# A two-block kernel in Strassen form: the next group's adapter gathers, the last pair's splits and one copy are put elsewhere

## The diff under test

The next group's first two B blocks are gathered ahead of its A rows and split at down's steps 0 and 1 (7 and 29 before). A rows go to low_raw's two buffers in turn, with a semaphore each, and are split at steps 13, 21, 29, 37 (3, 15, 28, 42 before). In the last pair, down's second and third blocks are split before the last silu operations, and the pair's hidden sums move into down, behind the split of the fourth block. The first copy of a group (s1) comes ahead of ScalarE's last two z blocks, and VectorE's last four.

```diff
@@ -70,13 +70,13 @@
 XT_STEPS = (8, 9, 10, 11, 26, 30, 31, 33)
-AT_STEPS = (3, 15, 28, 42)
-BG_STEPS = (7, 29)
+AT_STEPS = (13, 21, 29, 37)
+BG_STEPS = (0, 1)
 T4_STEP = 12
 R21_STEPS, R12_STEPS = (22, 24), (23, 25)
 R22_STEPS, C22_STEPS = (32, 34), (35, 36)
-C11_STEPS, C21_STEPS = (37, 38), (43, 44)
+C11_STEPS, C21_STEPS = (38, 39), (43, 44)
 AT_SLOTS = (25, 26, 28, 30)
@@ -299,7 +299,7 @@
         idx_step = sem("row_index_step")
         idx_ready = sem("row_indices")
-        a_in = sem("adapter_a_in")
+        a_in = [sem(f"adapter_a{n}_in") for n in range(2)]
         a_first_in = [sem(f"first_adapter_a_in{n}") for n in range(UNITS)]
         b_in = [sem(f"adapter_b_in{n}") for n in range(2)]
@@ -399,7 +399,7 @@
         def b_home(g, u):
-            return (0, 1, 0, 1)[u] if g == 0 else (1, 1, 1, 0)[u]
+            return u % 2
         def b_count(g, u):
@@ -709,14 +709,14 @@
             def gather_a(g, u):
-                if g:
-                    wait(pool, at_split, 4 * g + u)
+                if g and u >= 2:
+                    pool.wait_ge(at_split, UNITS * g + u - 1)
                 for s in range(8):
                     sample = GS * g + 8 * u + s
-                    dst = a_first[:, u, s] if g == 0 else low_raw[0][:, s * KD * RANK1:(s + 1) * KD * RANK1]
+                    dst = a_first[:, u, s] if g == 0 else low_raw[u % 2][:, s * KD * RANK1:(s + 1) * KD * RANK1]
                     pool.indirect_dma_start(dst, None, t["lora_a"],
                                             bass.IndirectOffsetOnAxis(ap=ia_u[:, sample:sample + 1], axis=0)
-                                            ).then_inc(a_in if g else a_first_in[u], 16)
+                                            ).then_inc(a_in[u % 2] if g else a_first_in[u], 16)
             def gather_b(g, u):
@@ -742,17 +742,16 @@
                 if g == 1:
                     pool.wait_ge(dw_split, 3 * PAIRS)
+                gather_b(g, 0)
+                gather_b(g, 1)
+                pool.wait_ge(bg_split, UNITS * g + 1)
                 gather_a(g, 0)
-                gather_b(g, 0)
-                gather_a(g, 1)
-                pool.wait_ge(bg_split, UNITS * g + 1)
-                gather_b(g, 1)
-                gather_a(g, 2)
                 pool.wait_ge(bg_split, UNITS * g + 2)
-                gather_b(g, 2)
-                gather_a(g, 3)
-                pool.wait_ge(at_split, UNITS * g + 4)
-                gather_b(g, 3)
+                for u in range(1, UNITS):
+                    gather_a(g, u)
+                for u in (2, 3):
+                    pool.wait_ge(at_split, UNITS * g + u + 1)
+                    gather_b(g, u)
         @block_.scalar
@@ -814,8 +813,8 @@
             def at_high(g, u):
                 if g:
-                    act.wait_ge(a_in, 128 * (UNITS * (g - 1) + u + 1))
-                    src = low_raw[0][:].rearrange("p (s k r) -> p k s r", k=KD, r=RANK1)
+                    act.wait_ge(a_in[u % 2], 128 * (2 * (g - 1) + u // 2 + 1))
+                    src = low_raw[u % 2][:].rearrange("p (s k r) -> p k s r", k=KD, r=RANK1)
                 else:
                     act.wait_ge(a_first_in[u], 128)
@@ -876,6 +875,8 @@
                 act.wait_ge(b_in[b_home(g, u)], 16 * b_count(g, u))
                 wait(act, z_full, 8 * g + (4 if u >= 2 else 0))
+                if (g, u) == (1, 0):
+                    act.wait_ge(dw_out, 80 * PAIRS)
                 high(bg_r[:, u % 2, 0], low_raw[b_home(g, u)][:]).then_inc(bg_hi, 1)
@@ -928,7 +929,12 @@
                 z_copy(g, 1, 2)
                 z_copy(g, 1, 3)
-                for n in range(6, len(ZORD)):
+                for n in range(6, 12):
+                    z_high(g, n)
+                act.wait_ge(prod_done, 14 * PAIRS * g + 2)
+                act.wait_ge(z_split, 14 * g + 10)
+                act.activation(s1[:], BA[:], ACT.Copy).then_inc(s1_made, 1)
+                for n in range(12, len(ZORD)):
                     z_high(g, n)
@@ -963,11 +969,10 @@
                 q = TILES * g + PRODS * p
                 last = p == PAIRS - 1
-                act.wait_ge(prod_done, 14 * n + 2)
-                act.wait_ge(z_split, 14 * (g + 1))
-                wait(act, mul_done, 4 * n - 1)
-                act.activation(s1[:], BA[:], ACT.Copy).then_inc(s1_made, 1)
                 if p:
+                    act.wait_ge(prod_done, 14 * n + 2)
+                    act.wait_ge(mul_done, 4 * n - 1)
+                    act.activation(s1[:], BA[:], ACT.Copy).then_inc(s1_made, 1)
                     w_high(q + 3)
                     w_high(q + 4)
@@ -988,16 +993,15 @@
                     plain_high(p)
                     combined_high(p)
+                if last:
+                    act_high(g, 1)
+                    act_high(g, 2)
                 act.wait_ge(c21_made, n + 1)
                 act.activation(s1[:, 0], s1[:, 0], ACT.Silu).then_inc(silu_done, 1)
-                if last:
-                    act_high(g, 1)
                 if not last:
                     w_high(q + 9)
                 act.wait_ge(c12_made, n + 1)
                 act.activation(u2[:, 0], u2[:, 0], ACT.Silu).then_inc(silu_done, 1)
-                if last:
-                    act_high(g, 2)
             def down(g):
@@ -1251,7 +1255,7 @@
             def at_low(g, u):
                 dve.wait_ge(at_hi, UNITS * g + u + 1)
-                src = (low_raw[0][:].rearrange("p (s k r) -> p k s r", k=KD, r=RANK1) if g else
+                src = (low_raw[u % 2][:].rearrange("p (s k r) -> p k s r", k=KD, r=RANK1) if g else
                        a_first[:, u].rearrange("p s (k r) -> p k s r", k=KD))
                 low(at_r[g % 2][:, u, 1].rearrange("p k (s r) -> p k s r", r=RANK1), src,
@@ -1438,6 +1442,8 @@
                 dve.wait_ge(prod_done, 14 * n + 6)
                 dve.wait_ge(s1_made, n + 1)
+                if p == 0:
+                    dve.wait_ge(z_split, 14 * (g + 1))
                 wait(dve, mul_done, 4 * n)
                 dve.tensor_tensor(u2[:], s1[:], BB[:], ALU.add).then_inc(u2_made, 1)
@@ -1463,6 +1469,7 @@
                 if last:
                     act_low(g, 1)
+                    act_low(g, 2)
                 dve.wait_ge(prod_done, 14 * n + 14)
                 dve.wait_ge(c21_made, n + 1)
@@ -1470,14 +1477,15 @@
                     w_low(q + 9)
                 multiply(g, p, 3, 4, u2[:, 0], u2[:, 1])
-                hidden_sums(g, p)
-                if last:
-                    act_low(g, 2)
+                if not last:
+                    hidden_sums(g, p)
             def down(g):
...
                     if i + 3 < STEPS:
                         act_low(g, i + 3)
+                    if i == 0:
+                        hidden_sums(g, PAIRS - 1)
                     if i < PAIRS:
                         n = PAIRS * g + i
```

## The computation

```python
def _L1_cond_ref(x, adapter_ids, base_weight, base_bias, lora_A_w, lora_B_w):
    result = jnp.einsum('bsd,od->bso', x, base_weight) + base_bias
    A = lora_A_w[adapter_ids]          # one adapter per sample, rank 16
    Bw = lora_B_w[adapter_ids]
    h = jnp.einsum('bsd,brd->bsr', x, A)
    return result + jnp.einsum('bsr,bor->bso', h, Bw)

def _L1_ffn_ref(x, ...):               # weights are w * (su @ sv), hidden width 1792
    a = _anemll_linear(x, gate_w, gate_su, gate_sv)
    b = _anemll_linear(x, up_w, up_su, up_sv)
    return _anemll_linear(jax.nn.silu(a) * b, down_w, down_su, down_sv)

x = x + _L0_ffn_ref(_L0_cond_ref(x, ...), ...)
x = x + _L1_ffn_ref(_L1_cond_ref(x, itok_B_6_15, ...), ...)
```

## Baseline

| | before |
|---|---|
| time, median of 3 runs | 1263.0 us |
| profiled execution | 1261.47 us |
| its span | 1259.6 us |
| TensorE (PE) busy | 1184.5 us (94%) |
| VectorE (DVE) busy | 930.1 us (74%) |
| ScalarE (ACT) busy | 503.4 us (40%) |
| GpSimd (POOL) busy | 217.6 us (17%) |
| mean granted clock of TensorE, share of full | 0.989 |

### Its profile

One profiled execution on the slowest core, in us unless ns is written; L12 is line 12 of the kernel. 1 busy time (PEld: TensorE's weight loads), 2 busy tenths in 40 slices (PEclk: granted clock), 3 DMA queues, 4 the chain that ended last, 5 costly groups with the idle time before them and its releaser, 6 DMA issues. The chain is left out here.

```text
span 1259.6 us, 15414 instructions
## 1 busy us (share of the span) xinstructions
PE 1184.5 (94%) x5664; PEld 991.3 (79%) x5664; DVE 930.1 (74%) x1475; ACT 503.4 (40%) x873; POOL 217.6 (17%) x221
## 2 busy tenths in 40 slices
PE   0889999999989999999999999999999999999997
PEld 0678888887778878887888778878887888888786
DVE  8776765764889999738777885677778838777875
ACT  1322222243544445535333452533335525343343
POOL 5044237100000035411000232200003500000000
PEclk9889999999999999999999999999999999999999
DMA  8667877763267678523333684133348631333563
GB/s 290 206 197 239 252 244 235 265 225 129 92 226 250 211 266 319 178 75 88 101 92 115 225 299 163 34 101 92 101 136 283 218 124 52 97 88 107 192 233 126
DMA packets 120110, 219.41 MB, mean 174 GB/s; under 512 B 11234, under 2 KB 61538, under 8 KB 114275
## 3 DMA queue, kind: packets, MB, share of 16 engines
q1 hardware_dynamic: 114658, 210.02, 51.3%
q0 software_dynamic: 5376, 8.40, 2.0%
HBM read 172.08 MB, written 46.30 MB: 173 GB/s over the span
## 5 line engine op out<-in xcount | busy, mean ns | idle before, releaser
L717 POOL DMA_INDIRECT low_raw<-in_lora_a,ia_u x96 | 102.6, 1069 | 556.3 <-DVE at_r L1027 311.2
L1546 PE MATMUL bank_a<-z_r,w_r 128*128 128x512 f32 x672 | 161.9, 390 | 4.6 <-ACT s L969 4.6
L1546 PE MATMUL bank_d<-z_r,w_r 128*128 128x512 f32 x672 | 161.5, 389 | 3.0 <-DVE u L1468 3.0
L1546 PE MATMUL bank_c<-z_r,w_r 128*128 128x512 f32 x672 | 161.8, 390 | 1.0 <-DVE u L1449 1.0
L1546 PEld LDWEIGHTS bank_a<-z_r,w_r 128*128 128x128 f32 x672 | 125.6, 188 | 31.9 <-issue 6.2
L1546 PEld LDWEIGHTS bank_d<-z_r,w_r 128*128 128x128 f32 x672 | 126.1, 188 | 29.6 <-issue 3.4
L1546 PEld LDWEIGHTS bank_c<-z_r,w_r 128*128 128x128 f32 x672 | 125.9, 188 | 28.4 <-issue 2.2
L1027 DVE TENSOR_TENSOR w_r<-w_r 128x512 fp32r<-128x512 f32 x196 | 131.1, 686 | 0.9 <-ACT w_r L760 0.9
L760 ACT ACTIVATE act_r<-act 128x512 fp32r<-128x512 f32 x140 | 86.7, 628 | 75.6 <-PE bank_a L1546 29.8
L1027 DVE TENSOR_TENSOR act_r<-act,act_r 128x512 fp32r<-128x512 f32 x140 | 96.1, 689 | 26.0 <-ACT act_r L760 24.8
L760 ACT ACTIVATE w_r<-w_r 128x512 fp32r<-128x512 f32 x196 | 110.9, 620 | 4.5 <-DMA w_r<-gate_up_scratch 4.5
(11 more groups left out here) (247 smaller groups left out, 1935.6 us busy)
## 6 DMA issues: line engine op xcount, KB each, us to landing
w_r<-gate_up_scratch SPq DMA_DIRECT2D x84, 512.0 KB, 3.7
wdn<-down_split_scratch SPq DMA_DIRECT2D x28, 1024.0 KB, 5.7
wdn<-down_split_scratch SPq DMA_DIRECT2D x28, 768.0 KB, 5.4
toep<-kernel_scratch SPq DMA_DIRECT2D x32, 512.0 KB, 4.3
xa<-in_x_t SPq DMA_DIRECT2D x8, 1024.0 KB, 9.5
x_scratch<-x1t SPq DMA_DIRECT2D x8, 1024.0 KB, 6.5
res<-x_scratch SPq DMA_DIRECT2D x8, 1024.0 KB, 5.6
out_x<-res SPq DMA_DIRECT2D x8, 1024.0 KB, 5.0
```

The lines of the kernel that those rows point to most:

```text
L717: pool.indirect_dma_start(dst, None, t["lora_a"], bass.IndirectOffsetOnAxis(ap=ia_u[:, sample:sample + 1], axis=0)).then_inc(a_in if g els ...
L1546: last = pe.matmul(out, wk[a], xk[b], start=start and n == 0, stop=stop and n == total - 1, skip_group_check=more)
```

## On the chip

New time over old: 0.988, so faster.

| | before | after |
|---|---|---|
| median | 1262.51 us (4 runs) | 1247.97 us (4 runs, 1246.51 to 1250.22) |
| ratio, 95% interval | | 0.988 (0.9863 to 0.9897) |
| span of the profiled execution | 1259.6 us | 1248.4 us |
| PE busy | 1184.5 us | 1181.8 us |

What follows compares the result with a forecast made beforehand. Behind the front stage TensorE was taken to bound the kernel, so only its waits (21.7 us) could be won: 4.5 + 1.5 + 1 = 7 us off 1263.0, so 1256 us, stated as 1256.5 us, range 1251.5 to 1261.

Steps and rivals of the forecast that it cites:

- The opening of down: Start of down, 9.9 us in four waits: with blocks two and three split ahead, about 4.5 us won in all.
- The A rows: In down, the second A split's late gather, bank_b's 1.8 us: earlier gather into its own buffer wins 1.5 us.
- The first copy: Bank_a's 3.5 us in three groups: copy runs in ScalarE's idle time, next bank waits instead, 1 us won.
- The way to the slower side: At step 13 ScalarE reaches the first A block before its rows, holding splits some 4 us: 1268 us; slower 0.06.

## Looking back

### Why the prediction was too small

It named the right direction and the main places, but passed one wait over; its range (1251.5 to 1261 us) lay above the measured 1247.97 us.

*The main cause of the 14.5 us.* TensorE's waits inside down went away: down of four groups took 285.8 us before and 274.1 after. The waits had two sources, and most of the gain came only when both were removed. A rows landed after ScalarE came to them, and the split of down's third block stood behind sums and products. With the gathers' part alone (B rows first, two buffers for the A rows, other split steps) the kernel gained 2.4 us (1259.18 us), with the last pair's part alone (second and third block split early, hidden sums moved into down) it lost 13 us (1274.84 us), with both it gained 12.4 us (1249.08 us), all by the ratios; the whole change, with the copy, gained 14.5 us.

*The opening of down: 4.5 us forecast, 5.5 measured.* The forecast was that with the second and third blocks split early the first four steps run through and the fifth waits about 1.5 us in three groups, 0.5 us in the last. From the second group on the mechanism holds: there the fifth step's split was forecast 1.1 us late, and the trace shows 1.10 us; with the slowed steps behind it the opening lost 1.8 us in groups 2 and 3 and 0.75 us in the last. But the sum came so near by two errors that partly cancel. In the first group VectorE's last sum came later against down, and its opening gained 0.3 us in place of 0.9. In the third group the clock gave 1.6 us that were not in the forecast: before, it had stood at half at the opening wait (kernel before; length, busy us and count of PE, PEld, DVE, ACT and POOL, PEclk, DMA share, GB/s), and after it did not.

```profile
948.00:951.40 3.40, 3.40 (x9) 2.64 (x10) 2.51 (x5) 0.63 (x1) 0.00 (x0) 0.54 1.04 358
```

*The A rows: 1.5 us forecast, 6.0 measured. This is the step that failed.* The step was: the second A split of a group waits for its rows, and an earlier gather into a buffer of its own ends that wait. It counted only the 1.8 us that TensorE waited in bank b. The same view of waits held 2.5 us in bank d for act_r, which the prediction passed over. They were the same wait once more: the fourth A block of three groups, gathered behind the third B block, landed 2.0 to 2.3 us after ScalarE had come to it. With the second and fourth A split merely put 3 and 4 steps later both waits vanished (a new one came at the 33rd step), without any work taken from VectorE. The prediction had also sized bank b's wait by the idle time alone; with the slowed start of the next matmuls the wait at the 20th step cost 2.7 us over three groups and the one at the 47th 3.3 us. With 6.0 us in this place its sum would have been 11.5 us, which only reaches the edge of its range; the opening gave 1.0 us more than forecast, and some 1.9 us lie in none of its three terms.

*The first copy: 1 us forecast, about 0.8 us measured.* With the copy moved alone the unit stages and pairs of groups 2 to 4 became 0.8 us shorter; the whole change shortened them by 1.1. The wait was passed on to the next bank, as forecast: in the whole change bank a's 3.5 us became bank c's 2.5 us. Alone, the copy gave 1259.12 us, more by the ratio (0.997) than these rows explain.

*The way to the slower side,* ScalarE coming to the first A block too early, did not occur in the whole change: none of ScalarE's twelve A splits waited, the first of the second group at 724.17 us among them. But the mechanism is real. In the kernel with the last pair's part alone ScalarE waited 7.37 us for rows, and TensorE 6 us, in each of three groups. What the prediction lacked was a reason why rows would be late: there the first gather took 4.76 us, 1.15 before, while VectorE's queue had no pause. In the whole change, whose gathers start at down's opening, the longest took 1.43 us.

*What stays open.* The medians differ by 14.5 us and the two profiled executions by 11.2; 12.7 us are found in down and in the unit stages and pairs of groups 2 to 4. In the profiled executions the kernel after lost 2.5 us of them in the front stage and the first group's pairs and won 0.9 us behind the last matmul. Where the rest of the 14.5 us lies in the executions without a trace is not shown; halved clocks, which differ from run to run, are a likely place.

### What to carry to other kernels

When a queue is in order, a split that waits for a DMA holds everything behind it: list each such point and compare landing with arrival, the last one too, and count every row of the view of waits that has the same releaser. Judge parts of a change together where one makes an engine denser and the other frees the transfers that the engine needs; here one part alone lost 13 us and was worth 10 us beside the other (0.9981 to 0.9902). Behind a single buffer, moving the use later moves the next fill too: with two A splits 3 and 4 steps later the wait came back at the 33rd step, while with two buffers and earlier gathers no A split waited.

### What the runs showed of the hardware that was not expected

*GpSimd's indirect DMAs can be held up by an unbroken VectorE queue.* Of the 96 A gathers into low_raw in the kernel after, the longest took 1.43 us; with the last pair's part alone it was 4.77 us (view of the tile low_raw: count, ns min/median/max, first and last start), first the kernel after, then that one:

```profile
L717 POOL DMA_INDIRECT low_raw<-in_lora_a,ia_u x96: 940/945/1429, 472.5 to 985.8; - x96
```

```profile
L717 POOL DMA_INDIRECT low_raw<-in_lora_a,ia_u x96: 940/978/4766, 453.3 to 1018.6; - x96
```

In that kernel twelve gathers took 2.1 to 4.8 us. Nine of them ended only once VectorE's starts, 0.60 us apart until then, had come 0.66 us or more apart; for the three of 2.77 us the pace slackened by 0.01 to 0.02 us only. With seven of VectorE's operations in each down (the differences t1) left out of that kernel, the first gather of the second group took 1.46 us at the same DMA traffic (390 GB/s against 387). The Trainium skill, page "SBUF — State Buffer", section "Who interferes with whom", states that a VectorE instruction with two SBUF inputs contends with a GpSimd instruction that reads SBUF. The trace agrees for the gather of 4.76 us in the second group: it reads its row index from SBUF, and it was held over seven VectorE operations in a row that had both inputs in SBUF. Not every gather beside such a queue was held, and the kernel before had held ones too, six of 2.16 us at its third A blocks. Its second group shows one of each, the first of them at the same pace of VectorE (0.60 us):

```profile
713.33 1.15 POOL L717 DMA_INDIRECT low_raw<-in_lora_a,ia_u  x1 [141.13 <-DVE at_r L1027]
...
753.34 2.16 POOL L717 DMA_INDIRECT low_raw<-in_lora_a,ia_u  x1 [0.30 <-issue]
```

What decides between the two was not tried.

*The clock of TensorE fell at waits of 2.4 to 6 us, but not at each.* In the kernel with the gathers alone it stood at half (1.2 of 2.4 GHz) behind the 2.36 us wait in three groups; in the kernel before behind one of three such waits, and not behind its waits of 3.03 and 2.85 us in the first group. In the profiled execution after, it fell at a wait of 3.65 us in the first group (TensorE: length, busy us and count, PEclk, DMA share, GB/s):

```profile
349.00:356.00 7.00, 5.09 (x12) 0.52 0.93 327
```

The 5.09 busy us of that window would have taken about half at the full clock, so the fall cost some 2.5 us; this execution was the longest of the four. So a wait's price here is its idle time and sometimes 1.5 to 2.5 us more; the shorter waits in the opening after, 0.3 to 1.6 us, were followed by no fall.
